# Bucket products of four heads at once in the four banks of the scores, in a hashed attention on one core

### Which function is being tuned?

```python
q = (x @ Wq + bq).reshape(b_, s_, H, D)
...
proj = jnp.einsum('bshe,ey->bshy', qa, hyperplanes)
bits = (proj >= 0).astype(jnp.int32)
buckets = jnp.einsum('bshy,y->bsh', bits, 2 ** jnp.arange(NH, dtype=jnp.int32))
...
scores = jnp.einsum('bhid,bhjd->bhij', qh, qh) / math.sqrt(E)
same = (bkt[:, :, :, None] == bkt[:, :, None, :]).astype(scores.dtype)
att = jax.nn.softmax(scores * (C - 2.0 + same), axis=-1)
out = jnp.einsum('bhij,bhjd->bhid', att, vh)
```

### What does the change do?

The bucket products of an image are written for four heads at once, in the form of the scores, into the four banks of `ps_s`; one ScalarE instruction makes the factor of all four, and the scores of the same image are then written into the same banks. There is one buffer `fac` instead of two. The bank `ps_f` becomes `g2`, which mean, variance and values now use, and the maxima are turned in the free part of `ps_o`'s bank. The orders of TensorE, ScalarE and VectorE are new.

```diff
-        fac = [n.sb(f"fac{im}", [128, 4, 3 * T], BF16) for im in range(2)]
+        fac = n.sb("fac", [128, 4, 3 * T], BF16)
...
-        g0, g1 = n.ps("g0", [128, 512]), n.ps("g1", [128, 512])
+        g0, g1, g2 = (n.ps(x, [128, 512]) for x in ("g0", "g1", "g2"))
         ps_s = n.ps("s", [128, 4, 512])
-        ps_f = n.ps("f", [128, 512])
         ps_o = n.ps("o", [128, 512])
...
-                def scores(s, im):
-
-                    p, q = s.i + 1, qp[s.mod(1, 3)]
-                    pe.wait_ge(sem("qe"), 2 * p + 2)
-                    after(pe, sem("stt"), 2 * p + im)
+                def strips(x, w, sem_name):
+
                     for g in range(2):
                         for j in range(4):
                             at = slice(32 * j, 32 * j + 32)
-                            mm(ps_s[:, j, g * T:(g + 1) * T], q[at, g, im, 0:128], q[at, g, im, 0:T],
-                               start=True, stop=True)
+                            mm(ps_s[:, j, g * T:(g + 1) * T], x[at, g, w, 0:128], x[at, g, w, 0:T], start=True, stop=True)
                     for g in range(2):
                         for j in range(4):
                             at = slice(32 * j, 32 * j + 32)
-                            last = mm(ps_s[64 * g:64 * g + 64, j, 2 * T:3 * T], q[at, g, im, 128:TP], q[at, g, im, 0:T],
+                            last = mm(ps_s[64 * g:64 * g + 64, j, 2 * T:3 * T], x[at, g, w, 128:TP], x[at, g, w, 0:T],
                                       start=True, stop=True)
-                    last.then_inc(sem("s"), 1)
-
-                def buckets(s, d, im, j):
-
-                    p, b = s.i + d, bits[s.mod(d, 2)]
-                    at = slice(32 * j, 32 * j + 32)
+                    last.then_inc(sem(sem_name), 1)
+
+                def scores(s, im):
+
+                    pe.wait_ge(sem("fe"), 2 * s.i + (3 + im))
+                    strips(qp[s.mod(1, 3)], im, "s")
+
+                def buckets(s, d, im):
+
+                    p = s.i + d
                     pe.wait_ge(sem("bits"), 2 * p + 2)
-                    after(pe, sem("fe"), 8 * p + (4 * im + j))
-                    for g in range(2):
-                        mm(ps_f[:, g * T:(g + 1) * T], b[at, g, im, 0:128], b[at, g, im, 0:T], start=True, stop=True)
-                    for g in range(2):
-                        last = mm(ps_f[64 * g:64 * g + 64, 2 * T:3 * T], b[at, g, im, 128:TP], b[at, g, im, 0:T],
-                                  start=True, stop=True)
-                    last.then_inc(sem("f"), 1)
+                    after(pe, sem("stt"), 2 * p + im)
+                    strips(bits[s.mod(d, 2)], im, "f")
...
                     pe.wait_ge(sem("exp"), 4 * c + (2 * im + 2))
                     pe.wait_ge(sem("ve"), c + 1)
                     after(pe, sem("osb"), 2 * c + im)
+                    until(pe, sem("nmT"), 2 * s.i + (2 if im else 3), 2 * PAIRS)
                     p = scr[par][im]
...
-                    p, g = s.i + 1, g0
+                    p = s.i + 1
                     pe.wait_ge(sem("max"), 2 * p + (im + 1))
-                    if im:
-                        pe.wait_ge(sem("ve"), p + 1)
-                    else:
-                        until(pe, sem("bits"), 2 * p + 3, 2 * PAIRS)
-                        if s.it is None:
-                            until(pe, sem("nmT"), 2 * s.i + 2, 2 * PAIRS)
+                    after(pe, sem("nmT"), 2 * p + im)
+                    after(pe, sem("osb"), 2 * s.i + im)
                     for x in range(2):
-                        mm(g[32 * x:32 * x + 32, 0:128], nm[im][:, x, :], ident[:], start=True, stop=True)
+                        mm(ps_o[32 * x:32 * x + 32, N2:N2 + 128], nm[im][:, x, :], ident[:], start=True, stop=True)
                     for x in range(2):
-                        last = mm(g[32 * x:32 * x + 32, 128:T], nm[im][:, 2, :], ident[:, 64 * x:64 * x + REM],
-                                  start=True, stop=True)
+                        last = mm(ps_o[32 * x:32 * x + 32, N2 + 128:N2 + T], nm[im][:, 2, :],
+                                  ident[:, 64 * x:64 * x + REM], start=True, stop=True)
                     last.then_inc(sem("mT"), 1)
...
                 def project(s):
                     p, x = s.i + 2, xh[s.mod(2, 3)][:, :, 0:T]
                     pe.wait_ge(sem("xh"), p + 1)
+                    until(pe, sem("bits"), 2 * p - 1, 2 * PAIRS)
+                    mm(g0[:, 0:N2], wq[:, 0, :], x, start=True, stop=True).then_inc(sem("q"), 1)
+                    until(pe, sem("bits"), 2 * p, 2 * PAIRS)
                     until(pe, sem("att"), s.i - 2, PAIRS)
-                    if s.it is None:
-                        until(pe, sem("vrow"), s.i + 4, PAIRS)
-                        until(pe, sem("bits"), 2 * s.i + 4, 2 * PAIRS)
-                    mm(g1[:, 0:N2], wq[:, 0, :], x, start=True, stop=True).then_inc(sem("q"), 1)
-                    until(pe, sem("nmT"), 2 * s.i + 2, 2 * PAIRS)
-                    mm(g0[:, 0:N2], wq[:, 1, :], x, start=True, stop=True).then_inc(sem("q"), 1)
+                    mm(g1[:, 0:N2], wq[:, 1, :], x, start=True, stop=True).then_inc(sem("q"), 1)
+
+                def mean(s):
+                    after(pe, sem("vrow"), s.i + 4)
+                    until(pe, sem("ve"), s.i + 1, PAIRS)
+                    mm(g2[:, 0:N2], mean_w[:], h_of(s.i + 4), start=True, stop=True).then_inc(sem("mean"), 1)
...
+                def values(s):
+                    until(pe, sem("cent"), s.i + 5, PAIRS)
+                    until(pe, sem("vrow"), s.i + 4, PAIRS)
...
                 def planes(s):
                     p, q = s.i + 2, qp[s.mod(2, 3)]
                     pe.wait_ge(sem("qe"), 2 * p + 2)
                     mm(g0[:, 0:N2], hyp[:], q[:, 0, :, 0:T], start=True, stop=True).then_inc(sem("hyp"), 1)
-                    until(pe, sem("cent"), s.i + 5, PAIRS)
                     mm(g1[:, 0:N2], hyp[:], q[:, 1, :, 0:T], start=True, stop=True).then_inc(sem("hyp"), 1)
 
                 def variance(s):
                     pe.wait_ge(sem("sq"), s.i + 5)
+                    pe.wait_ge(sem("cent"), s.i + 5)
+                    until(pe, sem("ve"), s.i + 2, PAIRS)
+                    mm(g2[:, 0:N2], mean_w[:], sqr[:], start=True, stop=True).then_inc(sem("var"), 1)
...
                 def step(s):
+                    if s.has(2):
+                        project(s)
+                    if s.has(4):
+                        mean(s)
                     if s.has(1):
                         scores(s, 0)
-                        buckets(s, 1, 1, 0)
-                    if s.has(2):
-                        project(s)
-                    if s.has(1):
-                        buckets(s, 1, 1, 1)
-                    if s.has(4):
-                        mean(s)
                     if s.has(-1):
                         weighted(s, -1, 1)
-                    if s.has(1):
-                        buckets(s, 1, 1, 2)
                     if s.has(2):
                         planes(s)
                     if s.has(1):
-                        buckets(s, 1, 1, 3)
+                        values(s)
+                        buckets(s, 1, 1)
+                    if s.has(4):
+                        variance(s)
+                    if s.has(1):
                         maxima(s, 0)
                         scores(s, 1)
-                    if s.has(4):
-                        variance(s)
-                    if s.has(2):
-                        buckets(s, 2, 0, 0)
-                    if s.has(1):
-                        values(s)
-                    if s.has(2):
-                        buckets(s, 2, 0, 1)
                     if s.has(0):
                         weighted(s, 0, 0)
-                    if s.has(2):
-                        buckets(s, 2, 0, 2)
                     if s.has(-2):
                         numerators(s)
                     if s.has(2):
-                        buckets(s, 2, 0, 3)
+                        buckets(s, 2, 0)
                     if s.has(1):
                         maxima(s, 1)
                 steps(pe, LEAD, LAG, LOOP0, step)
...
-                def same(s, d, im, j):
+                def same(s, d, im):
 
                     p = s.i + d
-                    act.wait_ge(sem("f"), 8 * p + (4 * im + j + 1))
-                    after(act, sem("stt"), 2 * p + (im - 1))
-                    fn(fac[im][:, j, :], ps_f[:, 0:3 * T], ACT.Relu, bias=col[:, 3:4], scale=2.0).then_inc(sem("fe"), 1)
+                    act.wait_ge(sem("f"), 2 * p + (im + 1))
+                    after(act, sem("stt"), 2 * p + im)
+                    fn(fac[:], ps_s[:, :, 0:3 * T], ACT.Relu, bias=col[:, 3:4], scale=2.0).then_inc(sem("fe"), 1)
...
                 def step(s):
                     if s.has(-1):
                         exponentials(s, -1, 1, 1)
-                    if s.has(1):
-                        same(s, 1, 1, 0)
                     if s.has(2):
```

(104 more changed lines are left out.)

### Where does the old version spend its time?

How to read it: one execution, slowest core, us unless ns; L and a number is a source line. 1 busy time by engine, 2 the same in 40 slices (tenths; PEclk the granted TensorE clock), 3 DMA queues, 4 the chain that set the end, 5 groups by cost and what they waited for, 6 DMA issues and landing times. The chain is left out here.

```text
span 3517.5 us, 98959 instructions
## 1 busy us (share of the span) xinstructions
PE 3066.6 (87%) x33498; PEld 1923.8 (55%) x33499; DVE 2054.7 (58%) x3997; ACT 1692.3 (48%) x2899; POOL 1702.9 (48%) x2918
## 2 busy tenths in 40 slices
PE   4996998988988988989489999999999998388887
PEld 2442554544544544545256666666666665277776
DVE  8994565665655655656245555555555554355554
ACT  3332565665655655656145544445444553144443
POOL 4773565555655555556223444444444445333333
PEclk8995787888887887888589999999999998699999
DMA  5311343444443433434201222122121223255554
GB/s 232 121 61 38 115 119 117 126 121 118 132 116 108 131 117 111 125 117 129 59 23 50 65 63 62 59 65 62 61 60 61 65 65 100 96 180 178 178 178 146
DMA packets 227278, 363.09 MB, mean 103 GB/s; under 512 B 66480, under 2 KB 132144, under 8 KB 225712
## 3 DMA queue, kind: packets, MB, share of 16 engines
q1 hardware_dynamic: 210480, 308.29, 29.2%
q0 software_dynamic: 15232, 37.98, 3.0%
q10 hardware_dynamic: 1152, 11.08, 0.8%
HBM read 299.40 MB, written 46.57 MB: 98 GB/s over the span
## 5 line engine op out<-in xcount | busy, mean ns | idle before, releaser
L931 POOL TENSOR_TENSOR lsh_scr<-lsh_scr,lsh_nmb 128x507 f32<-128x507 f32 x512 | 586.8, 1179 | 293.9 <-DMA lsh_nmb<-maxima 284.5
L1448 DVE TENSOR_REDUCE att_nmx<-att_s 128x6 f32<-128x1014 f32 x256 | 311.3, 1216 | 335.3 <-PE att_s L1185 334.7
L752 ACT ACTIVATE lsh_fac<-lsh_f,lsh_col 128x507 bf16<-128x507 f32 x512 | 350.4, 684 | 197.1 <-PE lsh_f L598 187.6
L829 DVE SCALAR_TENSOR_TENSOR lsh_scr<-lsh_fac,lsh_s 128x2028 f32<-128x2028 bf16 x128 | 290.2, 2267 | 207.2 <-PE lsh_s L585 207.2
L1354 ACT ACTIVATE att_prob<-att_s 128x1014 f32<-128x1014 f32 x256 | 260.4, 1017 | 202.6 <-PE att_s L1185 201.2
L1623 POOL DMA_INDIRECT t_sorted<-att_rows,att_dest x192 | 192.2, 1001 | 288.7 <-DVE att_dest L1551 246.0
L1780 POOL DMA_INDIRECT out<-moe_ys,moe_ids x176 | 170.3, 968 | 296.7 <-DVE moe_ys L1880 290.1
L837 DVE TENSOR_REDUCE lsh_nm<-lsh_scr 128x12 f32<-128x2028 f32 x128 | 289.0, 2258 | 0.2
L736 ACT ACTIVATE lsh_scr<-lsh_scr 128x1014 f32<-128x1014 f32 x256 | 266.1, 1040 | 35.3 <-POOL lsh_scr L931 21.7
L596 PE MATMUL lsh_f<-lsh_bits 32*128 32x169 bf16 x1024 | 176.2, 255 | 84.2 <-ACT lsh_fac L752 84.2
L217 PE MATMUL tok_pst<-tok_xg,tok_w 128*128 128x384 f32 (+1 forms) x520 | 203.3, 536 | 51.4 <-DMA tok_w<-in_wtok 29.3
(11 more groups left out here) (259 smaller groups left out, 7088.5 us busy)
## 6 DMA issues: line engine op xcount, KB each, us to landing
lsh_nmb<-maxima SPq DMA_DIRECT2D x128, 676.0 KB, 4.6
moe_w<-in_w SPq DMA_DIRECT2D x176, 256.0 KB
lsh_nmb<-maxima SPq DMA_DIRECT2D x256, 169.0 KB, 5.2
moe_xs<-t_sorted SPq DMA_DIRECT2D x176, 129.0 KB
att_rb<-reciprocals SPq DMA_DIRECT2D x64, 338.0 KB
tok_blk<-in_xblk SPq DMA_DIRECT2D x14, 896.0 KB, 4.5
hT<-in_ximg ACTq DMA_DIRECT2D x8, 1352.0 KB, 9.9
tok_pat<-in_xpatch SPq DMA_DIRECT2D x13, 832.0 KB, 6.2
```

What stands on the lines that cost most here:

```text
L752: fn(fac[im][:, j, :], ps_f[:, 0:3 * T], ACT.Relu, bias=col[:, 3:4], scale=2.0).then_inc(sem("fe"), 1)
L829: nc.vector.scalar_tensor_tensor(scr[s.mod(1, 2)][im][:], fac[im][:], 30.0, ps_s[:, :, 0:3 * T], ALU.add, ALU.mult).then_inc(sem("stt"), 1)
L931: nc.gpsimd.tensor_tensor(v, v, nmb[im][:, :, j, :], ALU.add).then_inc(sem("sub"), 1)
L1448: nc.vector.tensor_reduce(nmx[im][:, :, 32 * j + D:32 * j + D + 33:32].rearrange("p x j -> p j x"), ps_s[:, j:j + 2, 0:3 * T].rearrange("p ...
```

### What were the times without the change?

| | |
|---|---|
| time, median of 3 runs | 3527.46 us (3524.26 to 3533.41) |
| the profiled execution | 3519.67 us, its span 3517.5 us |
| TensorE matmul busy | 3066.6 us (87%) |
| VectorE busy | 2054.7 us (58%) |
| GpSimd busy | 1702.9 us (48%) |
| ScalarE busy | 1692.3 us (48%) |
| mean granted TensorE clock | 0.883 of full speed |

### What was expected?

TensorE was taken to bound the attention: 3.0 us of matmuls and 1.3 of waits removed, 1.5 to 2 added, net 2.6 us a step, 166 us in 64 steps, plus some 20 by the clock: 3340 us, range 3240 to 3440.

### Did it help?

Run time went down by 4.2%.

| | before | after |
|---|---|---|
| time, median of 4 runs | 3530.28 us (3524.26 to 3533.41) | 3379.26 us (3369.88 to 3389.89) |
| ratio, 95% interval | | 0.9575 (0.9541 to 0.9609) |
| span of the profiled execution | 3517.5 us | 3367.7 us |
| TensorE busy, whole program | 3066.6 us | 2759.2 us |
| ScalarE busy, whole program | 1692.3 us | 1589.2 us |

The time is 151.0 us lower, all of it in the attention. The last two lines come from the first and the last start of the instruction `products` in the two profiles, which are 127 half steps apart.

A forecast was written before the change was run, and what follows sets the result against it.

The forecast's parts named there:

- TensorE bounds the kernel where the change acts: In the attention's steps, TensorE is the bound: busy 1082.59 of 1200 us, 18.5 us of a 20.5 us step.
- The buckets' matmul time falls by 3.0 us a step: On TensorE, eight serial groups of about 4.8 us a step become two strips of at most 0.9 us each.
- 1.3 us a step of waits go: TensorE's waits for ScalarE to free the one bank between bucket groups disappear: 84.2 us in all, 1.3 us a step.
- The waits that the change adds are 1.5 to 2 us a step: TensorE newly waits for the wide factor before the second scores, and second maxima for the row maximum: 1.5 to 2 us.
- The clock may add some 20 us: TensorE's clock, less broken by short waits, may add some 20 us of gain over the attention.
- Net 2.6 us a step, and 0.3 more by the clock: Per attention step, removed matmuls and waits less added waits give 2.6 us, 166 us in 64 steps; clock some 20 more.
- The loop through the four banks is shorter than the step: Factor, scores and product sharing four banks take 14.6 us for two images, under the resulting step of 17.6 us.
- Slower, if waits drop the clock to 0.65: If alternation leaves TensorE idle in pieces, its clock drops to 0.65: 21.6 us a step, 3595 us; slower, chance 0.11.

### Why was the prediction right?

It forecast 3340 us, range 3240 to 3440, and 3379.26 was measured: 151.0 us less than before, a ratio of 0.9575 (0.9541 to 0.9609), where some 187 were forecast.

**The main cause.** Before, TensorE's own stream set the step: its bucket matmuls head by head (4.38 us a step), its waits for ScalarE over one bank (1.28 us), and the low clock at which the rest then ran (0.82 on the mean). Taking the buckets out of the kernel before made it 149 us faster; taking them out of the kernel after, only 8, which the noise does not tell from nothing. The change made them nearly free. That it is the stream as a whole, and not one part of it, two runs show: the kernel before with the bucket matmuls cut short but every wait kept took 3344 us, and with all bucket matmuls but without six of eight waits and factor instructions 3386. Each alone brings 142 us or more, and both at once, in the kernel before without buckets, no more than the better of the two (from the attention's first product to its last 1176.8, 1214.7 and 1179.4 us, and 1358.9 before). The waits cost more than their length: with six of eight gone the step was 2.3 us shorter, of which TensorE's idle time gave 0.7 and its other matmuls, at a clock of 0.88 instead of 0.82, gave 1.5. The change takes away most of both, and adds waits of its own.

Point by point:

- *TensorE bounds the kernel where the change acts.* Right for the kernel before: three versions of it with less work or fewer waits on TensorE were 142 to 185 us faster, though no instruction of VectorE or GpSimd was made shorter, and in the fastest of the three ScalarE had all of its work too.
- *The buckets' matmul time falls by 3.0 us a step.* Right, a little low: TensorE's time for them fell by 3.3 us, from 4.38 to 1.06, as a strip of bf16 took 0.53 us and not 0.9 while the eight groups had taken 4.38 and not 4.8. The wide factor instruction took 1.94 us where 2.3 was put.
- *1.3 us a step of waits go.* Right: 1.28.
- *The waits that the change adds are 1.5 to 2 us a step.* This is the term that was mis-sized most: they are 3.5 us. The two that were named, for the factor (0.66 us) and for the second row maximum (1.65 us), came to 2.3. Three were not seen in the diff: the variance now waits for the values' copy, since both use the bank `g2` (0.66 us); the second projection waits for the division, which frees `g1` (0.35 us); and the first one for its input (0.22 us).
- *The clock may add some 20 us.* Right in kind, far too small: TensorE's other matmuls, as many as before, took 15.07 us a step before and 13.73 after, 1.3 us or some 86 us in 64 steps, at a mean granted clock of 0.91 instead of 0.82.
- *Net 2.6 us a step, and 0.3 more by the clock.* 2.53 was measured in the same 900 us (21.69 against 19.15), clock included. Without the clock's 1.3 us the net was some 1.2, half of what was put: the added waits were 1.5 to 2 us too low. The clock's share, 1.0 us too low, made up for most of that. That the sum came out so near was luck in part.
- *The loop through the four banks is shorter than the step.* Right: in the kernel after, the scores wait only 0.66 us a step for the factor. The 17.6 us that were to result were not reached, though. They were counted from a step of 20.5 us, which is the median step before; steps in which the loop turns round are longer, so the mean was 21.4. The median step was 18.1 us after, and without any bucket work still 18.4 in the old order and 18.0 in the new one: something else holds it there.
- *Slower, if waits drop the clock to 0.65.* It did not come to that, but the mechanism is there: behind a 1.75 us wait for the row maximum the granted clock fell to 0.59 for a stretch of 3 us. It is less than before, where it was 0.50 to 0.54 for 6 us of a step, behind a wait of 1.26 us for the factor.

The change's other parts were tried too. The one wide ScalarE instruction is worth 24.5 us against four. Four heads side by side are worth 50 us against the same sixteen matmuls head by head in the same place: 2.6 us of matmuls a step cost 0.86, since TensorE's waits for the row maximum and behind the values' copy, together 2.0 us shorter, took in most of it. Without buckets the new orders brought nothing that can be told, 3382 us for the kernel before and 3372 for the kernel after; what they bring with the buckets in place was not tried by itself.

**What stays open** is what sets the floor of 18.6 to 18.7 us that the mean step keeps without buckets, and why the low clock lasts longer in a step before than after: with the short bucket matmuls the waits for the factor were longer, 2.33 us a step, and the mean clock was 0.91. For the floor, the loop of scores, product, row maximum and, behind it in TensorE's order, the projections was one guess: with the second maxima put behind the projections that wait fell from 1.65 to 0.45 us a step, but another of 2.47 us came up behind ScalarE, and the kernel took 3411 us. The way of the maxima through DRAM, for which GpSimd waits 4.2 us a step (198.5 us in 47 steps), is the other guess; no run shortened it.

### What carries over to other kernels?

Where an engine works in order, price its matmuls and its waits together and look for the floor below them: a run with the suspect work taken out altogether tells about how much a better form of it can win, here 149 us, before one argues about the form. It is no strict bound: with the work only made short the same kernel won 185 us. When buffers are moved to new banks, list for every bank who writes it next and on which engine the reader stands; two of the three waits that the forecast missed were of that kind. Work that lies where its engine waits anyway costs a fraction of its busy time (here 0.86 us for 2.6), and the gain from removing it is as small (0.2 us for 1.1).

### What was not expected of the hardware?

- Taking small matmuls out slowed the rest. With 1.1 us a step of bucket matmuls taken out of the kernel after, the waits beside them grew, the mean granted clock fell from 0.91 to 0.86, and TensorE's busy time fell from 14.79 to only about 14.3 us a step. The clock was 0.84, 0.59 and 1.00 in three stretches of the kernel after around one wait of 1.75 us. The Trainium skill's page "TensorE: Matmul & The Clock Gate", section "HAM oscillation — how this bites in real kernels", tells of a kernel whose waits for DMA bring the clock back down again and again; the trace agrees, though the waits here are for other engines.
- One ScalarE instruction of 2028 columns over four banks took 1.94 us, four of 507 columns 4 x 0.684 = 2.74 us.
- The kernel with short bucket matmuls and every wait kept was 36 us faster than the change itself and, in the attention, not slower than the kernel before without any buckets (1176.8 against 1179.4 us).
